# Layernorm pieces dealt out by a clock from four queues, and the last pair of each half unit with its values product ahead of the side groups

## The edit

Two things. On TensorE, in the last pair of every half unit (`s % 8 == 6`) the two values products are issued ahead of the side groups of that pair; all other pairs keep their order. In `services`, the single list of pieces becomes four queues (L, Y, F, and the additions of disha to the feed-forward weight). A clock in estimated microseconds runs along with VectorE's stream: every norm, eviction and mask moves it to the time at which its input is expected and adds its own duration, and pieces are laid in, whichever queue's head can begin first, only as far as they end before the next pair's evictions (or norm) are expected. A piece that waits for GpSimd's reciprocal root counts as ready 0.85 us behind its statistics. `norm` stands ahead of the evictions of its pair. The third residual tile's load (`xo`, 2) is issued right behind the last L piece instead of at step 196. The instructions themselves are the same.

```diff
--- before.py
+++ after.py
@@ -250,18 +250,37 @@
         self.dve = [[] for _ in range(NG + len(self.tail) + 1)]
         self.sp = [[] for _ in range(NG + len(self.tail) + 1)]
         self.pool = [[] for _ in range(NG + len(self.tail) + 1)]
-        chain, stored = [], set()
-        cost = {"ev": 0.75, "norm": 0.65, "mk": 0.25, "mq": 0.25, "weff": 0.75, "La": 0.7, "Lb": 1.2, "Lc": 0.9,
-                "Ya": 0.7, "Yb": 1.2, "Yc": 1.5, "Yd": 0.7, "Ye": 1.2, "Yf": 0.9, "Fa": 0.7, "Fb": 1.2,
-                "Fc": 1.2, "Fd": 1.4}
+        chains, stored = {"L": [], "Y": [], "F": [], "w": []}, set()
+        cost = {"mk": 0.25, "mq": 0.25, "weff": 0.7, "La": 0.7, "Lb": 1.2, "Lc": 0.85,
+                "Ya": 0.7, "Yb": 1.2, "Yc": 1.6, "Yd": 0.7, "Ye": 1.2, "Yf": 0.85, "Fa": 0.7,
+                "Fb": 1.2, "Fc": 1.15, "Fd": 1.3}
+        hop = 0.85
+        clock, stats_at = [0.0], {}
+
+        def spend(c, begin=0.0):
+            clock[0] = max(clock[0], begin) + c
 
         def put(s, it):
             self.sp[s].append(it)
 
-        def drain(s, upto=None, most=1):
-            while chain and (most > 0 or upto in chain):
-                it = chain.pop(0)
-                most -= cost[it[0]]
+        def drain(s, upto=None, most=0.0):
+            while True:
+                some = []
+                for k, c in chains.items():
+                    if c and (upto is None or upto in c):
+                        it = c[0]
+                        begin = stats_at.get(k, 0.0) + hop if it[0] in ("Lc", "Yc", "Yf", "Fc") else 0.0
+                        some.append((max(clock[0], begin), k))
+                if not some:
+                    break
+                begin, k = min(some, key=lambda v: v[0])
+                it = chains[k][0]
+                if begin + cost[it[0]] > most and upto is None:
+                    break
+                chains[k].pop(0)
+                spend(cost[it[0]], begin)
+                if it[0] in ("Lb", "Yb", "Ye", "Fb"):
+                    stats_at[k] = clock[0]
                 self.dve[s].append(it)
                 if it[0] in ("Lb", "Yb", "Ye", "Fb"):
                     self.pool[s].append(("rs", it[0], it[1]))
@@ -275,6 +294,8 @@
                     put(s + 1, ("ls", it[1]))
                     if it[1] + 1 < NTC:
                         put(s + 1, ("xl", it[1] + 1))
+                    else:
+                        put(s + 1, ("xo", 2))
 
         def after(g, s):
             if g[0] == "V":
@@ -300,7 +321,7 @@
             elif g[0] == "Y":
                 drain(s, ("Yc", g[1] - 1), 0)
                 self.dve[s].append(("ev", g))
-                chain.extend([("Ya", g[1])] if g[2] == 0 else
+                chains["Y"].extend([("Ya", g[1])] if g[2] == 0 else
                              [(i, g[1]) for i in ("Yb", "Yc", "Yd", "Ye", "Yf")])
                 if g[2] == 1:
                     stored.add(("Y", g[1]))
@@ -311,11 +332,13 @@
             else:
                 drain(s, ("Fd", g[1] - 1), 0)
                 self.dve[s].append(("ev", g))
-                chain.extend([("Fa", g[1])] if g[2] == 0 else
+                chains["F"].extend([("Fa", g[1])] if g[2] == 0 else
                              [("Fb", g[1]), ("Fc", g[1]), ("Fd", g[1])])
 
         mask = [(0, ("mk", 0, 1)), (0, ("mq", 1)), (7, ("mk", 0, 2)), (7, ("mq", 2))]
-        room = 0.0
+        fills = [sum((hi - lo) * self.cost(g) for g, lo, hi in self.fill[s]) for s in range(1, NG, 2)]
+        ends = [sum(hi == self.parts(g) for g, lo, hi in self.fill[s]) for s in range(1, NG, 2)]
+        begin = 0.0
         self.pool[0] = [("wk", 0, 2), ("wq", 2), ("wv", 0, 2)]
         for s in range(NG):
             u, st = divmod(s, NST)
@@ -324,29 +347,28 @@
             if 8 <= s < 72 and s % 4 == 0:
                 self.pool[s].append(("wu" if s < 40 else "wf", (s - 8) // 4 % 8))
             if 112 <= s < 120:
-                chain.append(("weff", s - 112))
+                chains["w"].append(("weff", s - 112))
             if s == 180:
                 self.sp[s].append(("xo", 0))
                 self.sp[s].append(("xo", 1))
-            if s == 196:
-                self.sp[s].append(("xo", 2))
             if s == 6:
                 self.sp[s].append(("xl", 0))
             if s in [self.ln_step(tc) for tc in range(NTC)]:
                 tc = [self.ln_step(tc) for tc in range(NTC)].index(s)
-                chain[:0] = [("La", tc), ("Lb", tc), ("Lc", tc)]
+                chains["L"] += [("La", tc), ("Lb", tc), ("Lc", tc)]
             if s in [self.turn_step(tc) for tc in range(NTC)]:
                 put(s, ("lt", [self.turn_step(tc) for tc in range(NTC)].index(s)))
             while mask and mask[0][0] <= s:
                 self.dve[s].append(mask.pop(0)[1])
-            for g, lo, hi in self.fill[s]:
-                if g[0] == "F" and g[2] == 0 and lo == 0:
-                    drain(s, ("Yf", g[1]), 0)
-                if hi == self.parts(g):
-                    after(g, s)
+                spend(0.25)
+            if s % 2 == 0:
+                continue
+            pair = s // 2
+            last = max(1.96, 1.2 + fills[pair])
             if st % 8 == 7:
                 n = s // 8
                 self.dve[s].append(("norm", n))
+                spend(0.75, begin + 1.2)
                 if n < NSUB and (n % 2 or 8 * n >= NGL):
                     put(s + 1, ("ob", n))
                     b, w, fc = self.units[self.step(s)[0]]
@@ -356,19 +378,28 @@
                             stored.add(("ob", n + i))
                             if n + i < 2 or ("Y", n + i - 2) in stored:
                                 put(s + 3, ("ao", n + i))
-            room = min(room, 0.5) + 1.05
-            had = len(self.dve[s])
-            room -= sum(cost[it[0]] for it in self.dve[s])
-            drain(s, None, room)
-            room -= sum(cost[it[0]] for it in self.dve[s][had:])
+
+            at = begin + (1.08 if st % 8 == 7 else 0.56)
+            for g, lo, hi in self.fill[s]:
+                if g[0] == "F" and g[2] == 0 and lo == 0:
+                    drain(s, ("Yf", g[1]))
+                at += (hi - lo) * self.cost(g)
+                if hi == self.parts(g):
+                    after(g, s)
+                    spend(0.72, at + 0.15)
+
+            begin += last
+            if pair + 1 < len(fills):
+                ahead = begin + max(1.96, 1.2 + fills[pair + 1]) - 0.72 * ends[pair + 1]
+                drain(s, None, ahead - (0.05 if st % 8 == 5 else -0.4))
         for i, g in enumerate(self.tail):
             after(g, NG + i)
-            drain(NG + i, None, 8)
+            drain(NG + i, None, 1e9)
         for n in (NIT - 2, NIT - 1):
             self.dve[-1].extend([("Ta", n), ("Tb", n)])
             self.pool[-1].append(("rs", "Ta", n))
             self.sp[-1].append(("out", n))
-        assert not chain and not mask
+        assert not any(chains.values()) and not mask
         self.rs_at = {}
         for items in self.pool:
             for it in items:
@@ -745,11 +776,16 @@
                 for k in (s + 2, s + 3):
                     if k < NG:
                         s_step(k)
+            early = s % 8 == 6
+            if early:
+                av_step(s)
+                av_step(s + 1)
             for k in (s, s + 1):
                 for g, lo, hi in tt.fill[k]:
                     group(g, lo, hi)
-            av_step(s)
-            av_step(s + 1)
+            if not early:
+                av_step(s)
+                av_step(s + 1)
         for g in tt.tail:
             group(g, 0, tt.parts(g))
         for k in range(2):
```

## The program it belongs to

```python
def _layernorm(x, axis=-1, eps=1e-5):
    m = jnp.mean(x, axis=axis, keepdims=True)
    v = jnp.var(x, axis=axis, keepdims=True)
    return (x - m) / jnp.sqrt(v + eps)

# _L0_attn_ref: b, t, e = x.shape = (16, 2048, 1024), h = 16 heads of s = 64, scale = 1/8
    keys = x @ jnp.triu(Wk).T
    queries = x @ jnp.tril(Wq).T
    values = x @ Wv.T
    ...
    dot = jnp.einsum('bqhs,bkhs->bhqk', queries, keys) * scale
    att = jax.nn.softmax(dot, axis=-1)
    out = jnp.einsum('bhqk,bkhs->bqhs', att, values).reshape(b, t, e)
    return out @ Wu.T + bu
# _L0_ffn_ref:
    result = jnp.einsum('bsd,od->bso', x, weight)
    pooled = x.reshape(*x.shape[:-1], x.shape[-1] // r, r).sum(axis=-2)
    return result + pooled @ disha
# reference:
    x = x + _layernorm(_L0_attn_ref(_layernorm(x, axis=-1), Wk, Wq, Wv, Wu, bu), axis=-1)
    x = x + _layernorm(_L0_ffn_ref(_layernorm(x, axis=-1), weight, disha), axis=-1)
```

## The kernel as it stood

| what | value |
|---|---|
| time, median of 3 (lowest to highest) | 1230.34 us (1228.12 to 1230.64) |
| the profiled execution's own time, its span | 1224.87 us, 1223.3 us |
| spans of the 8 cores | 1214.8 to 1223.3 us |
| granted clock, by core | 0.984 to 0.990 |
| TensorE busy (matmul) | 1107.0 us, 90% |
| ScalarE busy | 1072.6 us, 88% |
| VectorE busy | 662.5 us, 54% |
| GpSimd busy | 118.8 us, 10% |
| DMA | 79 GB/s over the span |

### Profiler output for the unedited kernel

The page is one execution under the profiler, slowest core; times in us unless marked ns, Lnnn a source line. Parts: engine busy times, 40 slices in busy tenths (PEclk is TensorE's granted clock), DMA queues, the critical chain, the costliest instruction groups (busy, mean ns, idle before and its releaser), DMA issues.

```text
span 1223.3 us, 40524 instructions; the slowest of 8 cores (1214.8 to 1223.3 us)
## 1 busy us (share of the span) xinstructions
PE 1107.0 (90%) x15072; PEld 698.6 (57%) x15072; DVE 662.5 (54%) x1383; ACT 1072.6 (88%) x2099; POOL 118.8 (10%) x229
## 2 busy tenths in 40 slices
PE   3899999888999999999999999998999899998884
PEld 1577777555555576765755665555555555555541
DVE  5534556543666623335346535676665655575655
ACT  5779999899998999999999999998998899988760
POOL 2212110110000000000000000100101001000000
PEclk9999999999999999999999999999999999999987
DMA  9557743443358712112323211344523323523110
GB/s 257 127 84 154 137 102 97 118 101 61 80 96 159 118 45 43 24 32 58 69 30 71 62 39 40 76 88 90 104 75 81 86 75 73 101 63 99 45 62 35
DMA packets 140427, 102.70 MB, mean 84 GB/s; under 512 B 116304, under 2 KB 121680, under 8 KB 140240
## 3 DMA queue, kind: packets, MB, share of 16 engines
q1 hardware_dynamic: 128720, 83.45, 27.0%
q0 software_dynamic: 11520, 16.65, 9.9%
HBM read 67.96 MB, written 28.84 MB: 79 GB/s over the span
## 4 chain that ended last, share of the span: by engine, by line
PE 60%; ACT 13%; DVE 10%; issue 10%; DMA 3%; POOL 2%; DVEq 0%; POOLq 0%; SPq 0%; ACTq 0%
PE psS L595 15%; PE psO L624 15%; ACT pt L798 13%; PE psF L676 9%; PE psF L699 6%; PE psF L708 6%; PE psF L653 5%; PE psF L664 4%; DMA wqb<-wq 2%; DVE yt L865 1%; DMA xt<-x 1%; DVE fy L981 1%; POOL fy L1117 1%; DVE ob L887 1%; PE psS L598 1%
## 5 line engine op out<-in xcount | busy, mean ns | idle before, releaser
L798 ACT ACTIVATE pt<-psS 128x512 bf16<-128x512 f32 x2048 | 1034.5, 614 | 92.0 <-PE psS L598 89.4
L624 PEld LDWEIGHTS psO<-vp,pt 128*128 128x128 bf16 x8192 | 320.9, 98 | 142.8 <-issue 67.9
L624 PE MATMUL psO<-vp,pt 128*128 128x65 bf16 x8192 | 342.0, 194 | 38.4 <-DVE ob L887 21.2
L595 PE MATMUL psS<-qf,kfm 64*128 64x256 bf16 x2048 | 327.5, 272 | 18.6 <-ACT pt L798 15.8
L598 PE MATMUL psS<-qf,kfm 64*128 64x256 bf16 x2048 | 329.9, 274 | 1.2 <-issue 1.2
L595 PEld LDWEIGHTS psS<-qf,kfm 64*128 64x128 bf16 x2048 | 140.4, 94 | 90.2 <-issue 42.2
L676 PE MATMUL psF<-wvb,lnxt 128*128 128x256 bf16 x1024 | 136.0, 275 | 0.0
L598 PEld LDWEIGHTS psS<-qf,kfm 64*128 64x128 bf16 x2048 | 131.6, 94 | 1.1 <-issue 1.0
L699 PE MATMUL psF<-wut,aot 128*128 128x512 bf16 x480 | 128.3, 383 | 2.9 <-DVE qf L845 1.9
L708 PE MATMUL psF<-wft,lnx 128*128 128x512 bf16 x480 | 126.7, 381 | 2.0 <-DMA lnx<-lnb 1.8
L676 PEld LDWEIGHTS psF<-wvb,lnxt 128*128 128x128 bf16 x1024 | 90.9, 98 | 36.9 <-issue 25.1
(11 more groups left out here) (91 smaller groups left out, 675.1 us busy)
## 6 DMA issues: line engine op xcount, KB each, us to landing
xt<-x SPq DMA_DIRECT2D x54, 512.0 KB, 4.2
out<-xt SPq DMA_DIRECT2D x32, 512.0 KB, 2.7
o_b<-ob SPq DMA_DIRECT2D x56, 128.0 KB, 2.1
wvb<-wv POOLq DMA_DIRECT2D x8, 512.0 KB, 6.3
ln_b<-lnb SPq DMA_DIRECT2D x16, 256.0 KB, 3.0
wut<-x SPq DMA_DIRECT2D x4, 512.0 KB, 11.0
wft<-x SPq DMA_DIRECT2D x4, 512.0 KB, 19.9
wut<-wu POOLq DMA_DIRECT2D x8, 256.0 KB, 4.2
```

What stands on the lines that cost most here:

```text
L595: e.matmul(psS[:, ra + i * 256:ra + (i + 1) * 256], kfm[0:64, k0:k0 + 128], qf[0:64, q0:q0 + 256], start=(i == 0), stop=True, tile_positio ...
L624: m = e.matmul(ps[:, c0:c0 + 65], p[:, h * 512 + i * 256 + qb * 128: h * 512 + i * 256 + (qb + 1) * 128], vp[:, v0:v0 + 65], start=(kc == ...
L798: e.activation(pt[s % 4][:, h * 512:(h + 1) * 512], psS[:, r:r + 512], AF.Exp, scale=SCALE).then_inc(p_exp, 1)
```

## Expected

TensorE and ScalarE limit each other, with 26.3 us of TensorE's waits for VectorE to win back. Removing 19.5 us, with 6.5 us coming back, gives -13 us from 1230.3 us: about 1217 us, range 1205 to 1231.

## Timing with the edit

New time over old: 0.9975, so close to no change.

The changed kernel takes 1226.05 us (median of 22 runs), the kernel before 1228.07 us (median of 22 runs). The ratio is 0.9975, with a 95% interval of 0.9964 to 0.9986: 0.25% faster, where 1.1% was forecast. (Some executions were slowed on one die; the two medians include them, the ratios leave them out.) The profiled execution took 1225.80 us.

The account below looks back on a forecast made before the run.

Parts of the forecast that it names:

- Step 1: TensorE's waits for VectorE: four fifths of 21.2 us for the norm (17) and half of 5.1 for key evictions (2.5) go, 19.5 us.
- Step 2: At the values product, 16.7 us of waits for exponentials stand beside the norm loss, not counted among the 26.3 us to win back.
- Step 3: At the reordered pair's values product and where ScalarE is at 97%, a third of the gain, 6.5 us, returns as waits.
- Step 4: Whole kernel: the sum is -13 us from 1230.3 us, about 1217 us; no term for pieces the clock makes late.
- The forecast's own slower case: Values products moved ahead wait for exponentials, 19 us more; with pieces held back too long, about 1237 us; slower: chance 0.14.
- TensorE and ScalarE are nearly full: From 400 to 600 us they are busy 195.90 and 193.73 of 200 us, so little is left to win there.

## Looking back

### Why the prediction was wrong in size and right in direction

**The main cause.** The forecast was 13 us less by a gain of 19.5 us of which a third comes back; measured were 2 us less (1226.05 against 1228.07 us). The change removed the waits that it was expected to remove, and more, and gave nearly all of it back by making another piece of VectorE's work late. The clock of the change (TensorE's own is called the granted clock here) lays layernorm pieces in only where they fit ahead of the next norm or eviction. It knows when a piece can begin, but not by when its result is wanted. So the piece that writes the input of the feed-forward transpose slid towards its use, TensorE's wait for that transpose grew from 1.8 us (2 times) to 30.5 us (9 times, up to 6.7), and behind long stalls its matmuls ran at the lower clock. Of the 30 feed-forward groups 7 had that piece 4 steps or fewer ahead, where the kernel before had 5 at least; they are the seven stalls of 2.6 to 6.7 us, 28.9 of the 30.5 us. With those pieces forced to stand at least 8 steps ahead of the product that needs them, and no other edit, the wait was 2.0 us and the kernel took 1193.27 and 1195.40 us, 0.972 of the kernel before, instead of 0.9975. That is the gain that was lost.

The measured time lies between the forecast's bounds of 1205 and 1231 us, and it fell as was forecast, but both by luck: a gain larger than the forecast one and a loss that the forecast did not have nearly cancelled.

**Step 1: a norm queued behind a long piece, or uncovered, costs 21.2 us, and four fifths of that go; of 5.1 us for late key evictions half goes.** Right, and better than that: the two waits fell to 0.3 and 0.9 us. The new order alone took the first to 10.6 us and brought 0.7% (ratio 0.9928, 0.9907 to 0.9948). The queues and the clock alone, with the old order, took it to 1.5 us.

**Step 2: the 16.7 us that the values product waits for exponentials are ScalarE's, and stay.** Wrong, a misread row. The product waits for the norm and for the two exponentials of its own step. In 19 of these 21 waits (15.7 of the 16.7 us) it began 0.25 to 0.36 us behind the end of a norm, and its own exponentials had ended 1.5 to 3.3 us before. The profile names the signal that came last, and here that was a later exponential, not needed yet, which ended within the last 0.3 us. One such place in the kernel before:

```profile
725.60 0.17 DVE L880 RECIPROCAL rct<-psO 128x4 f32<-128x4 f32 x1
725.95 0.42 DVE L887 TENSOR_TENSOR ob<-psO,rct 128x256 bf16<-128x256 f32 x1 [0.17 <-DVE rct L880]
...
726.63 0.66 PE L624 MATMUL psO<-vp,pt 128*128 128x65 bf16 x16 [1.13 <-ACT pt L798]
```

The norm ends at 726.37 us, the product starts at 726.63; its own exponentials had ended 3.05 us before that. The price of late norms was so 36.8 of the 37.9 us of the two rows, and after the change 0.3 us is left (the other 1.0 us, at the last two products of the kernel, is ScalarE's before and after). The term at stake was under-sized by 15.7 us.

**Step 3: a third of the gain, 6.5 us, comes back as waits for exponentials, above all at the values product moved ahead.** Near in size and in the wrong place. The values product moved ahead did not wait for them. The wait ahead of the scores grew from 15.8 to 20.9 us, 5.1 us. That was the smaller part of what came back.

**Step 4, the one that failed most: the sum has no term for what the clock makes late.** It was put at nothing without a reason, though the diff showed it; measured were 28.7 us of added waits for the transpose, 5.6 us for query masks, and the lower clock behind them. The old code laid in a piece whenever there was room in a step, in the order of its list; the new code holds pieces back, and the only deadline that it has for this one is the forced drain, kept from the old code, at the very step at which the feed-forward group starts, where it secures the order and not the time. The transpose takes 3.3 us from issue to landing (median of 30) behind that; the one group whose piece was laid in only at its first step stood the longest, 6.74 us. The forecast's own slower case named pieces held back too long, but as the tail of another cause, and with 1237 us. The second late item was 6.2 us: a statistics piece that stood 6.50 us for a load which the piece before it had only just allowed, with a mask behind it. Moving that statistics piece back as well took another 7 us off (1187.33 us, ratio 0.9663, 0.9646 to 0.9681).

**The balance.** By the two profiles, TensorE's idle time changed by -36.6 (values product, norm and exponentials), -4.2 (key evictions), +28.7 (transpose), +5.6 (query masks), +5.1 (scores), which makes -1.4 us; smaller rows bring it to -6.2. Its busy time rose by 7.2 us with the same instructions. Together +1.0 us, which is the difference of the two profiled spans (1223.3 and 1224.3 us). These are single executions; over 22 runs each the medians differ by -2.0 us, and the ratio of 0.9975 means -3.1 us.

**The granted clock.** After the 6.74 us stall at 750 us the granted clock stood at 0.50 from 756 to 760 us and at 0.73 to 764, and five feed-forward matmuls took a median of 631 ns instead of 379. Between 60 and 1175 us the core that was profiled had 0.50 in eight stretches, 47.8 us in all, one at each of the seven long transpose stalls and one at the mask stall; the kernel before had four, 13.6 us in all. Once the transpose came in time, TensorE's busy time fell by 9.1 us (1114.2 to 1105.1) along with 21.3 us of its idle time (110.1 to 88.8), 30.4 us of span in all. So in this pair of runs a removed microsecond of stall gave about 1.4 us. The Trainium skill, "TensorE: Matmul & The Clock Gate", section "HAM oscillation — how this bites in real kernels", describes a kernel in which each wait of TensorE for a DMA lowers the clock for the matmuls behind it, at half rate. There a DMA stall costs more than its length, and this trace agrees for its long stalls, with 631 against 379 ns.

**How the parts add.** As ratios to the kernel before: new order alone 0.9928; queues and clock alone 1.0057; both 0.9975; queues with timely pieces, old order 0.9726; with the new order 0.9663. The order is worth 0.6 to 0.8% in each setting. The queues with timely pieces are worth 2.7%, and without them they cost 0.6%. That TensorE and ScalarE are nearly full did not limit the outcome: from 400 to 600 us, where ScalarE was at 97%, it did 389 instructions before and 397 with the new order and timely pieces, and from 800 to 1000 us 357 and 390.

What stays open: which of the waits left in the fastest kernel (7.7 us for norms, 20.4 us for exponentials ahead of the scores) could still be removed, and whether 8 steps is the best lead; only this one was tried. The earlier load of the third residual tile, a part of the change, was not run alone.

### What to carry to other kernels

A list scheduler for an in-order engine needs two times for each piece: when it can begin and by when its result must be there, counted back from the consumer through every hop, the DMA included. A change that keeps a busy engine's stream clear for one consumer should be checked for every other consumer of that stream, by counting the steps from each producer to its use before and after; here that count alone (0 to 4 steps in seven groups, where 5 was the least before) points at the seven long stalls, 28.9 of 30.5 us. The other two, of 0.4 and 1.2 us, had 6 steps, and so had six groups that waited under 0.2 us. The Trainium skill, "DMA: Bandwidth & Descriptors", section "Rules for kernel authors", asks to issue a DMA early and wait on its semaphore late; the runs agree: 30.5 us of waits with up to 6 steps' lead in half the groups, 2.0 us with at least 8 in all.

Where an instruction waits for two engines, look up in the kernel which instruction of each it needs, and in the timeline when that one ended, before its wait is booked to the one that the row names: 15.7 of 16.7 us booked to ScalarE here were waits for VectorE's norm.

### What the hardware showed beyond that

A lower clock followed shorter stalls as well, but not all of them. With the transpose's pieces 8 steps ahead, a 3.05 us wait for a norm that ended at 746.80 us went with a granted clock of 0.79 from 740 to 750 us and 0.87 from 750 to 760. In the kernel before, a wait of 1.86 us that ended at 923.87 us went with 0.83 from 920 to 930 us, while one of 1.91 us that ended at 949.61 us left it at 1.00 from 940 to 960. Stalls can thus be worth removing beyond their own length even where they look small beside a span of 1200 us.
